# Moving the middle part of a three-way split from VectorE to ScalarE, and splitting a small transfer, in a two-layer transformer kernel

## Chip, cores and metric

The kernel runs on one core of one Trainium2 chip. The metric is device time in microseconds (us), the median over several runs; lower is better.

## What is computed

The input `x` has 16 sequences of 256 tokens with 256 features. Two layers follow each other, each added to its input:

```
# layer 0, conditioned on t = cond_256, for x of (16, 256, 256)
x = x + L0(x)
  L0(x) = h + swiglu(rms(h, t)),  h = x + attention(rms(x, t))      # 16 heads of 16, hidden 1024
  rms(x, t)    = (t @ gw.T + gb) * x * rsqrt(mean(x*x) + 1e-6) + (t @ bw.T + bb)
  swiglu(x)    = silu(x @ gate_w.T) * (x @ hid_w.T) @ out_w.T
# layer 1
x = x + L1(x, mask, cond_256)
  L1: q, k, v = x @ Wq.T, x @ Wk.T, x @ Wv.T
      scores  = q k^T / 4, set to -inf where mask is true, then softmax, then @ v
      out     = (...) @ Wo.T
      result  = out / rms(out) * rms_scale * (1 + sc) + shift       # shift, sc from silu(cond) @ Wc.T + bc
```

All of it is float32. The mask is one row repeated over the queries, and in these inputs it hides at least the first 128 keys, so layer 1 takes the short path that handles only the second half of the keys.

## The kernel before

**Precision.** TensorE multiplies float32 data as a high and a low part (`mm3`: high x high, high x low, low x high, lines 524 to 526). Queries and keys are split in three bf16 parts, high, middle and low, which are stacked in the contraction dimension of the scores (`PARTS` = 96 rows). Three more rows carry the negated maximum of each query, also in three bf16 parts, and one row the mask; so the scores come out with the maximum already taken off.

**Pipeline.** The program goes through steps `s`. In each step several sequences are worked on at once, each at another stage: N (norm of sequence s+3), A (Q and K projections, s+2), V and B1 (value projection, and scores for the maxima, s+1), B2 (scores, exponentials and values, s), C (division, output projection, s-1), C2 and C3 (the swiglu of layer 0, s-2 and s-3) and R (result of layer 1, s-2). Sequences 0 to 15 are layer 0, 16 to 31 are layer 1. A step with layer 0 in it takes about 40 us and is dominated by the swiglu; from s = 19 on only layer 1 is left, and a step takes about 17 us. These are called late steps here. Every step has 8 slots `g`, and each engine walks through the slots in an order written out by hand (the five functions `step`). Engines meet through semaphores only, so an engine that waits holds up all that stands behind it in its own order.

**The split of Q and K.** The projection lands in an accumulation bank of TensorE (`work`). ScalarE copies the bank to bf16: the high part (`query_high`, line 1098, and line 1142 for K). VectorE's `qk_split` subtracts it from the bank twice: once into bf16, which is the middle part (line 917, semaphore `q_mid` or `k_mid`), and once into the float32 tile `rest` (line 921), which also frees the bank (`work_free`). POOL's `low_q` (line 1227) subtracts the middle part from `rest` and gives the low part (`q_low`, `k_low`). SP then writes the three parts to memory in HBM (`write_parts`, line 412) and reads them back stacked by rows (`read_stack`, line 422), and `scores_for_max` of the next step waits for the landing (`stack_loaded`). The split of Q stands in slot `q_slot(L)`, that of K in the slot after it: slots 1 and 2 with layer 0, slots 0 and 1 in late steps.

**What stands around it.** In slot 2 ScalarE makes `oh`, the high part of the divided attention output, from the bank of `divide_out` (lines 669 and 1111). VectorE's `o_split` makes the low part `ol` (line 908), and TensorE's output projection (line 524 with `oh`) waits for it in slot 3. In late steps the normalizing of the result (`normalize`, line 952), ScalarE's `affine` on it (line 1085), the copy `y` of the projection (line 1155) and POOL's square `dg` of `y` (line 1284) for the mean squares follow. POOL's add of the residual to the result (line 1299, slot 5) gives `out_ready`, and SP's `store_result` (line 427) writes the result.

**The shift rows.** The maxima are transposed by TensorE (`shift_transpose`, line 725), copied by ScalarE to 24 partitions of `rows` (`shift_store`, line 1093), and moved by SP to three rows of the query stack (`rows_in`, line 468, one transfer of 12 KB): partition 8 r + h of `rows` goes to row `MASKED + r`, head h. `scores` waits for them in slots 0 and 4 (`shift_loaded`). The mask row (line 434) is moved in a like manner in two steps.

**SP's order in a step:** next x, `rows_in(1)`, write Q's parts, write K's parts, wait for both writes, `read_stack` half 0, `rows_in(0)`, `store_result`, `read_stack` half 1.

## Time and profile before

| what | value |
|---|---|
| median of three runs | 998.85 us (993.96 to 1000.62) |
| profiled execution, its own time | 1000.62 us |
| its span, first to last instruction | 998.6 us |
| mean granted TensorE clock | 0.965 |
| busy share: TensorE, VectorE, ScalarE, GpSimd (POOL) | 91%, 60%, 51%, 42% |
| a step with layer 0 (301.37 to 341.14) | 39.77 us |
| a late step (812.32 to 829.13) | 16.81 us |

How to read it: PE is TensorE's matmuls, PEld its weight loads, DVE VectorE, ACT ScalarE, SP the engine that issues transfers (SPq is its queue). A line of a timeline gives the start from the span's start, the duration, the engine, the line of the code, the operation and output<-inputs; what stands in brackets is how long the engine was idle before it and what ended that. The next instruction of an engine may start a little before the duration of the one before it is over, so the pitch of a row of passes is shorter than their duration.

### The profile page before, as it was taken

Reading aid. Unit: us, or ns where it says so; the run is one execution under the profiler, and the core shown is the slowest. Engines: PE = TensorE matmul, PEld = TensorE weight load, DVE = VectorE, ACT = ScalarE, POOL = GpSimd, SP = SyncE. Lnnn points to the kernel's source line nnn. Section 1 sums busy time; section 2 is a strip of 40 time slices with the busy share of each in tenths; the row PEclk is TensorE's granted clock in tenths of the full one; section 3 lists DMA queues with packets and bytes.
Section 4 is the critical chain, followed back from the end, with each engine's and each line's share of the span. In section 5 each row is a group of like instructions: output and inputs, shape, how many; then the busy total and the mean of one; then the engine's idle time right before and its main releaser. Section 6 shows DMA issues by size and latency. Waiting matters only on the chain.

```text
span 998.6 us, 24252 instructions
## 1 busy us (share of the span) xinstructions
PE 911.2 (91%) x8188; PEld 780.4 (78%) x8188; DVE 595.5 (60%) x1168; ACT 514.2 (51%) x1066; POOL 416.9 (42%) x633
## 2 busy tenths in 40 slices
PE   3578899999999999999999999999998999999884
PEld 3456688888988988889888898898987777777663
DVE  3466557566565575665755766645646666666541
ACT  2135545535455465454554654554545666666552
POOL 5323344434444434334443443444444545454512
PEclk9669999999999999999999999999999999999987
DMA  6555423322233223322332233234235767676711
GB/s 204 113 106 114 101 65 74 78 65 44 64 75 73 64 59 71 82 43 64 74 72 66 50 89 88 49 67 91 66 73 131 172 148 167 151 165 153 165 30 34
DMA packets 81725, 91.28 MB, mean 91 GB/s; under 512 B 6432, under 2 KB 68672, under 8 KB 81664
## 3 DMA queue, kind: packets, MB, share of 16 engines
q1 hardware_dynamic: 81664, 90.49, 39.6%
q8 instruction: 35, 0.57, 0.3%
q14 instruction: 26, 0.21, 0.1%
HBM read 60.30 MB, written 29.36 MB: 90 GB/s over the span
## 4 chain that ended last, share of the span: by engine, by line
PE 76%; DVE 7%; issue 6%; ACT 5%; DMA 3%; POOL 2%; SPq 1%; POOLq 0%; DVEq 0%; ACTq 0%
PE work L524 12%; PE work L526 11%; PE work L525 11%; PE pvps L621 8%; PE s2ps L605 7%; PE s1ps L582 6%; PE work L709 4%; PE work L655 3%; PE acc L524 2%; PE acc L525 2%; PE acc L526 2%; PE s1ps L567 2%; DMA stack<-scr 2%; PE work L669 1%; PE work L717 1%
## 5 line engine op out<-in xcount | busy, mean ns | idle before, releaser
L1056 ACT ACTIVATE E<-s2ps 128x512 f32<-128x512 f32 x384 | 213.9, 596 | 198.3 <-PE s2ps L605 138.3
L881 DVE TENSOR_REDUCE nmax<-s1ps 128x2 f32<-128x512 f32 x256 | 164.0, 683 | 31.5 <-PE s1ps L582 31.2
L524 PE MATMUL work<-xch,Gh 128*128 128x256 f32 x512 | 153.5, 300 | 0.0
L1322 POOL TENSOR_TENSOR hl<-hf,hh 128x256 fp32r<-128x256 f32 x128 | 94.7, 740 | 132.7 <-PE acc L526 77.8
L526 PE MATMUL work<-xch,Gl 128*128 128x256 f32 x512 | 146.3, 286 | 0.0
L525 PE MATMUL work<-xcl,Gh 128*128 128x256 f32 x512 | 146.2, 286 | 0.0
L960 DVE SCALAR_TENSOR_TENSOR th<-th,work 128x256 f32<-128x256 f32 x128 | 53.5, 418 | 150.9 <-ACT th L1074 150.6
L605 PE MATMUL s2ps<-stack 100*128 100x256 bf16 x768 | 128.0, 276 | 0.0
L874 DVE TENSOR_REDUCE nmax<-s1ps 128x4 f32<-128x512 f32 x128 | 85.5, 685 | 38.5 <-PE s1ps L567 38.4
L524 PEld LDWEIGHTS work<-xch,Gh 128*128 128x128 f32 x512 | 98.6, 193 | 8.0 <-issue 6.6
L621 PE MATMUL pvps<-E,vaug 128*32 128x256 f32 x1536 | 96.5, 384 | 6.3 <-ACT E L1056 4.0
L526 PEld LDWEIGHTS work<-xch,Gl 128*128 128x128 f32 x512 | 99.2, 194 | 0.0
L525 PEld LDWEIGHTS work<-xcl,Gh 128*128 128x128 f32 x512 | 99.0, 193 | 0.0
L582 PE MATMUL s1ps<-stack 96*128 96x256 bf16 x512 | 82.9, 283 | 8.6 <-DMA stack<-scr 5.0
L1227 POOL TENSOR_TENSOR qp<-rest,qp 128x512 bf16<-128x512 f32 x32 | 37.1, 1159 | 127.8 <-DVE rest L921 127.8
L1074 ACT ACTIVATE th<-work 128x256 f32<-128x256 f32 x128 | 49.0, 383 | 70.4 <-PE work L526 70.4
L524 PE MATMUL work<-xnh,Wh 128*128 128x256 f32 x256 | 79.5, 311 | 2.0 <-DVE rest L921 0.8
L1227 POOL TENSOR_TENSOR kp<-rest,kp 128x512 bf16<-128x512 f32 x32 | 37.1, 1159 | 104.2 <-DVE rest L921 81.6
L605 PEld LDWEIGHTS s2ps<-stack 100*128 100x128 bf16 x768 | 68.0, 98 | 10.8 <-issue 0.8
L621 PEld LDWEIGHTS pvps<-E,vaug 128*32 128x32 f32 x1536 | 43.5, 109 | 39.9 <-issue 9.1
L525 PE MATMUL work<-xnl,Wh 128*128 128x256 f32 x256 | 74.5, 291 | 0.0
L526 PE MATMUL work<-xnh,Wl 128*128 128x256 f32 x256 | 74.2, 290 | 0.0
(131 smaller groups left out, 2185.0 us busy)
## 6 DMA issues: line engine op xcount, KB each, us to landing
stack<-scr SPq DMA_DIRECT2D x64, 384.0 KB, 4.4
stack<-scr SPq DMA_DIRECT2D x64, 256.0 KB, 5.2
scr<-qp SPq DMA_DIRECT2D x64, 192.0 KB, 2.3
scr<-kp SPq DMA_DIRECT2D x64, 192.0 KB, 2.3
stack<-scr SPq DMA_DIRECT2D x64, 128.0 KB, 5.6
X<-xT SPq DMA_DIRECT2D x16, 256.0 KB, 4.6
yT<-crm SPq DMA_DIRECT2D x16, 256.0 KB, 2.3
E<-w_ffn SPq DMA_DIRECT2D x2, 1024.0 KB, 6.0
```

The source lines that it names most:

```text
L524: mm(out, lh, rh, start=first, stop=False, skip_group_check=True)
L525: mm(out, lh, rl, start=False, stop=False, skip_group_check=True)
L526: return mm(out, ll, rh, start=False, stop=last, skip_group_check=True)
L582: last = mm(bank[:, T * i:T * (i + 1)], qst[par][0:PARTS, h, P * qh:P * (qh + 1)], kst[par][0:PARTS, h, :], start=st.L["B1"] == 0, stop=Tr ...
L605: last = mm(bank[:, T * i:T * (i + 1)], kst[par][0:ROWS, h, P * kh:P * (kh + 1)], qst[par][0:ROWS, h, :], start=not add_mask, stop=True, s ...
L621: last = mm(pvps[32 * i:32 * (i + 1), T * (j % 2):T * (j % 2 + 1)], v_of[:, kh, h, :], E[:, exp_slot(layer, st.full, h // 2, kh), T * (h % ...
L874: v.tensor_reduce(nmax[:, g // 4, :, 2 * (g % 4):2 * (g % 4) + 2], s1ps[g % 2][:, :].rearrange("p (q h t) -> p q h t", q=2, h=2), AX_X, AL ...
L881: v.tensor_reduce(nmax[:, g // 4, qh, 2 * (g % 4):2 * (g % 4) + 2], s1ps[u % 2][:, :].rearrange("p (h t) -> p h t", h=2), AX_X, ALU.max, n ...
L960: v.scalar_tensor_tensor(th[:, i % 2, :], th[:, i % 2, :], 1.0, bank[:, 0:T], ALU.add, ALU.mult).then_inc(silu_ready, 1)
L1056: a.activation(E[:, exp_slot(st.L["B2"], st.full, g, kh), :], s2ps[g % 2 if short else u % 2][:, :], ACT.Exp, scale=SCORE_SCALE).then_inc( ...
L1227: p.tensor_tensor(parts[:, lo_at, :, :], rest[:, :, :], parts[:, 1, :, :], ALU.subtract).then_inc(low, 1)
L1322: p.tensor_tensor(hl[:, i % 2, :], hf[:, i % 2, :], hh[:, i % 2, :].bitcast(F32), ALU.subtract).then_inc(h_low, 1)
```

## The change

- `qk_split` on VectorE no longer writes the middle part. It makes only `rest`, one pass instead of two.
- ScalarE gets `middle`: a copy of `rest` to bf16, at the end of slot `q_slot(L)` for Q and of the slot after it for K. It waits for `work_free` of the bank, that is for `rest`. POOL's low part waits for the middle part only.
- `rows_in` issues three transfers of eight partitions each instead of one of 24; what waits for `shift_loaded` counts 48 instead of 16 for each.
- POOL's residual add of the result moves from slot 5 to slot 2, ahead of the square `dg`, and SP's `store_result` from behind `rows_in(0)` to ahead of it.

```diff
--- before.py
+++ after.py
@@ -465,8 +465,9 @@
                 def rows_in(half_):
                     after(sp, s2_full, rows_used[half_])
                     after(sp, *rows_made[half_])
-                    sp.dma_start(qst[par if half_ else 1 - par][MASKED:ROWS, 8 * half_:8 * half_ + 8, :],
-                                 nT).then_inc(shift_loaded[half_], 16)
+                    for r in range(3):
+                        sp.dma_start(qst[par if half_ else 1 - par][MASKED + r:MASKED + r + 1, 8 * half_:8 * half_ + 8, :],
+                                     rows[8 * r:8 * r + 8, :]).then_inc(shift_loaded[half_], 16)
 
                 def load_swap(slot):
                     m = SWAPS.get((st.s0, slot))
@@ -499,10 +500,10 @@
                     mask_row_in(st, 0)
                     read_stack(par, 0)
                 load_swap(6)
+                if L["R"] is not None:
+                    store_result(st.n(-2 - B), result_made)
                 if L["B1"] is not None:
                     rows_in(0)
-                if L["R"] is not None:
-                    store_result(st.n(-2 - B), result_made)
                 if L["A"] is not None:
                     if L["B2"] is not None:
                         after(sp, s2_full, heads_used[1])
@@ -587,7 +588,7 @@
             def scores(st, g):
                 n, par = st.n(0), st.par
                 if g in (0, 4):
-                    after(pe, shift_loaded[g // 4], 16 * (n + 1))
+                    after(pe, shift_loaded[g // 4], 48 * (n + 1))
                 short = st.L["B2"] == 1 and not st.full
                 for kh in key_halves(st.L["B2"], st.full):
                     u = 2 * g + kh
@@ -908,17 +909,15 @@
                 v.tensor_tensor(flat(ol[:, :, :]), bank[:, :], flat(oh[:, :, :]).bitcast(F32), ALU.subtract)\
                  .then_inc(free, 1)
 
-            def qk_split(st, use, parts, hi_at, high, mid):
+            def qk_split(st, use, parts, hi_at, high):
 
                 n = st.n(2)
                 bank, free = opened(st, use)
                 after(dve, high, n + 1)
-                hi = parts[:, hi_at, :, :].rearrange("p c t -> p (c t)")
-                v.tensor_tensor(parts[:, 1, :, :].rearrange("p c t -> p (c t)"), bank[:, :], hi, ALU.subtract)\
-                 .then_inc(mid, 1)
 
                 after(dve, k_low if use == "Q" else q_low, n if use == "Q" else n + 1)
-                v.tensor_tensor(flat(rest[:, :, :]), bank[:, :], hi, ALU.subtract).then_inc(free, 1)
+                v.tensor_tensor(flat(rest[:, :, :]), bank[:, :],
+                                parts[:, hi_at, :, :].rearrange("p c t -> p (c t)"), ALU.subtract).then_inc(free, 1)
 
             def attention_residual(st):
 
@@ -993,17 +992,17 @@
                             normalize(st, "bcN", nrm[:, :, :],
                                       X[:, bass.ds(n, 1), :, :].rearrange("p o c t -> p (o c) t"))
                     if g == 0 and L["A"] == 1:
-                        qk_split(st, "Q", qp, 0, q_high, q_mid)
+                        qk_split(st, "Q", qp, 0, q_high)
                     if L["B1"] is not None:
                         maxima(st, g)
                         if g in (3, 7):
                             clamp_maxima(st, g // 4)
                     if g == 1 and L["A"] == 0:
-                        qk_split(st, "Q", qp, 0, q_high, q_mid)
+                        qk_split(st, "Q", qp, 0, q_high)
                     if g == 3 and L["C"] == 0:
                         attention_residual(st)
                     if g == q_slot(L, 1):
-                        qk_split(st, "K", kp, 2, k_high, k_mid)
+                        qk_split(st, "K", kp, 2, k_high)
                     if (g == 7 and L["C"] == 1) or (g == 6 and (L["N"] == 0 or L["C"] == 0)):
                         diagonals(st)
                     if L["C2"] is not None:
@@ -1089,13 +1088,18 @@
 
             def shift_store(st, half_):
                 bank, free = opened(st, f"sh{half_}")
-                after(act, shift_loaded[1 - half_], 16 * (st.n(0) + half_))
+                after(act, shift_loaded[1 - half_], 48 * (st.n(0) + half_))
                 a.copy(nT, bank[0:24, 0:P].bitcast(BF16)).then_inc(free, 1)
 
             def query_high(st):
                 bank, _ = opened(st, "Q")
                 after(act, q_written, 32 * st.n(2))
                 a.copy(qp[:, 0, :, :].rearrange("p c t -> p (c t)"), bank[:, :]).then_inc(q_high, 1)
+
+            def middle(st, use, parts, mid):
+                b, k = st.bank(use)
+                after(act, work_free[b], k + 1)
+                a.copy(parts[:, 1, :, :], rest[:, :, :]).then_inc(mid, 1)
 
             def step(st):
                 L = st.L
@@ -1179,6 +1183,10 @@
                         b, k = st.bank(("K", "K", "V", "Wo")[m])
                         act.wait_ge(work_full[b], k + 1)
                         a.copy(Wh[:, m, :, :], nrm[:, :, :]).then_inc(swap_hi, 1)
+                    if g == q_slot(L):
+                        middle(st, "Q", qp, q_mid)
+                    if g == q_slot(L, 1):
+                        middle(st, "K", kp, k_mid)
                     if g == 5 and st.s0 in RAW_SPLIT:
                         raw_high(RAW_SPLIT[st.s0])
             def short():
@@ -1219,11 +1227,9 @@
                 pool.wait_ge(stack_ones, 3 * i + 1)
                 p.memset(kst[i][PARTS:MASKED, :, :].bitcast(F32), 0.0).then_inc(stack_ones, 1)
 
-            def low_q(st, use, parts, lo_at, mid, low):
+            def low_q(st, parts, hi_at, lo_at, mid, low):
                 n = st.n(2)
                 after(pool, mid, n + 1)
-                b, k = st.bank(use)
-                after(pool, work_free[b], k + 1)
                 p.tensor_tensor(parts[:, lo_at, :, :], rest[:, :, :], parts[:, 1, :, :],
                                 ALU.subtract).then_inc(low, 1)
 
@@ -1265,7 +1271,7 @@
                             stack_constants(i)
                         pool.wait_ge(stack_ones, 6)
                     if g == q_slot(L):
-                        low_q(st, "Q", qp, 2, q_mid, q_low)
+                        low_q(st, qp, 0, 2, q_mid, q_low)
                     if g == 2:
                         if L["N"] == 0:
                             n = st.n(3)
@@ -1273,7 +1279,11 @@
                             after(pool, n_lo, n)
                             p.tensor_tensor(nrm[:, :, :], xb(n), xb(n), ALU.mult).then_inc(sq_n, 1)
                     if g == q_slot(L, 1):
-                        low_q(st, "K", kp, 0, k_mid, k_low)
+                        low_q(st, kp, 2, 0, k_mid, k_low)
+                    if g == 2 and L["R"] is not None:
+                        n = st.n(-2)
+                        after(pool, c_affine, 2 * (n + 1))
+                        p.tensor_tensor(crm[:, :, :], crm[:, :, :], xb(n - B), ALU.add).then_inc(out_ready, 1)
                     if g == 3 and L["C"] is not None:
                         b, k = st.bank("Wo")
                         after(pool, work_free[b], k + 1)
@@ -1293,10 +1303,6 @@
                             after(pool, work_full[b], k + 1)
                         p.tensor_tensor(xnl[1 - st.par][:, :, :], xb(n - B),
                                         xnh[1 - st.par][:, :, :].bitcast(F32), ALU.subtract).then_inc(n_lo, 1)
-                    if g == 5 and L["R"] is not None:
-                        n = st.n(-2)
-                        after(pool, c_affine, 2 * (n + 1))
-                        p.tensor_tensor(crm[:, :, :], crm[:, :, :], xb(n - B), ALU.add).then_inc(out_ready, 1)
                     if g == ms_slot(L):
                         inverse_roots(st)
                     if g == 5:
```

## Rows read from the trace of the kernel before

**Rows 1.** The page, part 1: busy us, share of the span, instructions.

```profile
PE 911.2 (91%) x8188; PEld 780.4 (78%) x8188; DVE 595.5 (60%) x1168; ACT 514.2 (51%) x1066; POOL 416.9 (42%) x633
```

**Rows 2.** Stretches: us, busy PE, PEld, DVE, ACT, POOL, clock, DMA share, GB/s.

```profile
812.32:829.13 16.81, 15.50 (x158) 12.40 (x162) 10.95 (x23) 10.46 (x20) 8.45 (x15) 1.00 0.67 158
750.40:753.80 3.40, 2.13 (x15) 1.88 (x13) 2.66 (x5) 2.40 (x5) 0.14 (x1) 0.69 0.41 121
```

**Rows 3.** Waits, whole span: us in total, times, longest us.

```profile
PEld work L524 <- DVE ol L908: 17.8, 15, 1.7
PE work L669 <- DVE rest L921: 2.8, 7, 1.0
```

**Rows 4.** Weight loads: the wait in three of eleven steps, scores, stack.

```profile
769.73 0.19 PEld L524 LDWEIGHTS work<-oh,Wh 128*128 128x128 f32 x1 [1.19 <-DVE ol L908]
...
820.11 0.19 PEld L524 LDWEIGHTS work<-oh,Wh 128*128 128x128 f32 x1 [1.19 <-DVE ol L908]
...
830.25 0.16 PEld L605 LDWEIGHTS s2ps<-stack 100*128 100x128 bf16 x2
...
937.51 0.19 PEld L524 LDWEIGHTS work<-oh,Wh 128*128 128x128 f32 x1 [1.18 <-DVE ol L908]
...
947.82 0.34 PEld L567 LDWEIGHTS s1ps<-stack 97*128 97x128 bf16 x4 [1.63 <-DMA stack<-scr]
```

**Rows 5.** Timeline of VectorE, a late step: start us, us, instruction [idle before].

```profile
818.17 0.69 DVE L917 TENSOR_TENSOR kp<-work,kp 128x512 bf16<-128x512 f32 x1 [1.32 <-ACT kp L1142]
818.78 0.68 DVE L921 TENSOR_TENSOR rest<-work,kp 128x512 f32<-128x512 f32 x1
819.38 0.68 DVE L908 TENSOR_TENSOR ol<-work,oh 128x512 fp32r<-128x512 f32 x1
```

**Rows 6.** Timeline of ScalarE, the late step.

```profile
817.49 0.58 ACT L1142 CAST kp<-work 128x512 bf16<-128x512 f32 x1 [0.67 <-PE work L526]
818.36 0.58 ACT L1111 CAST oh<-work 128x512 fp32r<-128x512 f32 x1 [0.28 <-PE work L669]
818.85 0.60 ACT L1056 ACTIVATE E<-s2ps 128x512 f32<-128x512 f32 x1
```

**Rows 7.** Line 1175, a ScalarE copy from memory: ns min/median/max.

```profile
L1175 ACT CAST xnh<-nrm x16: 617/617/618, 24.4 to 561.6; 128x512 fp32r<-128x512 f32 x16
```

**Rows 8.** Timeline of POOL, the late step.

```profile
819.54 1.16 POOL L1227 TENSOR_TENSOR kp<-rest,kp 128x512 bf16<-128x512 f32 x1 [3.89 <-DVE rest L921]
823.36 1.04 POOL L1284 TENSOR_TENSOR dg<-y 128x512 f32<-128x512 f32 x1 [2.66 <-ACT y L1155]
...
826.75 1.27 POOL L1299 TENSOR_TENSOR crm<-crm,X 128x512 f32<-128x512 f32 x1
```

**Rows 9.** Timelines of VectorE and of weight loads, a layer 0 step.

```profile
368.36 0.68 DVE L921 TENSOR_TENSOR rest<-work,qp 128x512 f32<-128x512 f32 x1
...
369.16 0.42 PEld L669 LDWEIGHTS work<-ident,on 128*128 128x128 f32 x4 [0.35 <-issue]
```

**Rows 10.** The chain that ended last, in the fill: start us, us.

```profile
53.42 0.69 DVE kp L917
...
95.72 0.44 DVE qp L917
```

**Rows 11.** Timeline of SP's issues, the late step, and line 434, the mask row.

```profile
816.89 0.76 SPq L468 DMA_DIRECT2D stack<-rows  x1
...
823.50 1.27 SPq L422 DMA_DIRECT2D stack<-scr  x3
826.27 0.75 SPq L468 DMA_DIRECT2D stack<-rows  x1
...
L434 SPq DMA_DIRECT2D stack<-rows x4: 689/694/710, 615.6 to 670.5; - x4
```

**Rows 12.** The page, part 6: issue, count, KB each, us to landing.

```profile
stack<-scr SPq DMA_DIRECT2D x64, 128.0 KB, 5.6
...
yT<-crm SPq DMA_DIRECT2D x16, 256.0 KB, 2.3
```

## Prediction

> **What bounds the kernel now.** Read the table of busy time first. TensorE is busy 91% of the span and no other engine comes near it [rows 1], so the time moves only where TensorE has to wait longer or shorter. The stretches say how full it is by stage: one step of the late stage, where only layer 1 is left, takes 16.81 us and has TensorE busy for 15.50 us of them, so about 1.3 us of each such step is waiting [rows 2]. The list of waits then says for whom. The weight loads of the output projection (L524) wait 17.8 us in 15 places for VectorE's `ol` (L908), and the transposes of `divide_out` (L669) wait 2.8 us in 7 places for VectorE's `rest` (L921) [rows 3]. Both releasers stand right beside the instructions that the change touches. The weight loads show that the first wait is the same in every late step: 1.2 us, from 769.73 to 937.51 in eleven steps in a row [rows 4]. So one late step has to be walked through with a pencil, and I take the one from 812 to 829 us.
>
> **The late step as it is.** TensorE finishes the K projection, and ScalarE copies its high part at 817.49 to 818.07. VectorE makes the middle part from 818.17, `rest` from 818.78 and `ol` from 819.38 to 820.07 back to back [rows 5]. ScalarE makes `oh` at 818.36, in the shadow of VectorE's first two passes [rows 6]. TensorE's output projection starts 0.05 us after `ol` ends, at 820.11 [rows 4]. What binds is therefore VectorE's row of three passes, at a pitch of 0.61 us each.
>
> **Part 1: the middle part moves from VectorE to ScalarE.** It removes 64 passes of VectorE of 0.69 us and adds 64 copies on ScalarE. The trace has no ScalarE copy of 128x512 from memory into bf16. From below it is bounded by the K copy out of the accumulation bank, 0.58 us [rows 6], from above by the like-sized copy from memory, 0.617 us [rows 7]; I take 0.62, since the source lies in memory there too. Where does the copy stand? In a late step the K copy is the last thing that ScalarE does in slot 1, and `middle` comes behind it, ahead of `oh` in slot 2. ScalarE works in order, so `oh` now has to wait for a copy which itself waits for VectorE's `rest`. Step by step: `rest` takes the place of the middle pass, 818.17 to 818.85. From the end of one `rest` to POOL's start 0.08 us pass (819.46 to 819.54, [rows 5, 8]), so `middle` starts at 818.93. The next copy on ScalarE follows at its length less 0.09 us (`oh` of 0.58 starts at 818.36, its successor at 818.85), so `oh` runs from 819.46 to 820.04. `ol` follows 0.10 us later, as the middle pass follows the K copy now, and runs from 820.14 to 820.82. The projection starts at 820.87. That is 0.76 us later than 820.11, a new wait with `oh` as its cause, although VectorE has a pass less to do. Everything queued behind on ScalarE (an exponential, the two affine halves of the result, the copy of `y`) and on VectorE (`normalize` of the result) moves with it, and so do POOL's square `dg` and TensorE's mean squares; none of it gives the 0.76 us back, because all of it hangs on the same projection.
>
> This holds for the eleven late steps. In the last of them the loss is hidden: the step after it waits 1.63 us for the stack to land at 947.82 [rows 4], and that landing does not move, since POOL's low part of K would start at 818.93 + 0.62 + 0.07 = 819.62 against 819.54 now [rows 8]. The store of K's parts and the read of the stack therefore start within 0.1 us of their present times. So 10 x 0.76 = **+7.6 us**. The Q split of a late step costs nothing: its `middle` comes after the exponential of slot 0 on ScalarE, where ScalarE next waits for scores anyway, and `rest` is earlier. If that idle time were gone, the price would be another 0.53 us a step.
>
> **Where it gives.** In the steps with layer 0 the order on ScalarE is kinder: between the Q copy and `oh` stands a tanh, and `divide_out` on TensorE waits for the bank that `rest` frees. The step at 369 us shows it: `rest` runs from 368.36, the transposes start at 369.16 after a gap of 0.35 us [rows 9]. `rest` will end 0.6 us earlier, and `middle` runs while TensorE transposes. Of the 2.8 us that L669 waits for `rest` [rows 3] I take **-2.5 us**. In the fill of the pipeline, before TensorE is full, three splits lie on the chain that ended last; the first and the last of them are shown [rows 10]. Each loses a pitch of 0.6 us, 1.8 together, but in two of those steps the copy also holds up exponentials or `oh` on ScalarE. I take **-1.5 us**, with 0 and -1.8 as ends.
>
> **Part 2: one transfer of the shift rows becomes three.** Each issue now takes 0.75 us [rows 11]. The one transfer whose destination has the new shape (one row, eight heads) is the mask row, 0.694 us [rows 11]. Three of them take about 3 x 0.70 = 2.1 us of SP, 1.4 more, 64 times. For half 1, SP would run from 816.89 to 819.0 and then write Q's parts until about 819.9, before POOL is done with K's low part (819.62 and 1.16, so 820.8): hidden by that wait. For half 0, the rows are issued from 827.03 (826.27 plus the 0.76 us of part 1), the third starts at 828.45, and the scores of the next step read them. Landing of a small transfer is not listed for these rows; the nearest listed ones take from 2.3 us (the result's store) to 5.6 us (the stack's reads) [rows 12]. The upper end is too much here, since the scores start at 830.25 [rows 4], 3.98 us after the present issue. So the last row lands between 830.75 and 832.4, and the scores, moved by part 1, want it at 831.01. I take the short end, and 0 as cost, as the reads ahead of it in the queue were issued from 823.50 and will be done; with 3.98 us it would cost 1.4 us in each late step. The Trainium skill, *DMA: Bandwidth & Descriptors*, section *Rules for kernel authors*, speaks against this part: it advises one large transfer for many small ones and calls anything under 64 KB mostly overhead. The trace agrees as far as it goes, with 0.75 us for the issue of 12 KB [rows 11]. By that rule the sum would go the way of rival A, below, and by the rows alone it stays.
>
> **Part 3: the residual add and the result's store come earlier.** POOL's add of 1.27 us moves from 826.75 to slot 2, where POOL waits 2.66 us for the copy of `y` before `dg` [rows 8]. It waits for ScalarE's affine halves, whose end lies about as far ahead of `y` as the add is long, so at worst 0.1 us of it shows; I put 0. After `dg` POOL has 1.2 us less to do before the inverse roots, but their diagonals aren't wanted until slot 1 of the next step, so that gives nothing either. SP's store (0.42 us) is issued before the rows instead of after. Its wait for the add ends about when SP is free of the stack read at 824.8, so it should not hold up the rows, which are not made before 827.0.
>
> **The sum.** +7.6 - 2.5 - 1.5 = +3.6 us. The profiled execution took 1000.62 us (span 998.6 and 2.0 around it) and would take 1004.2. It is 1.8 us above the median of the three runs shown, 998.85, and the sum is an amount to add to either: 998.85 + 3.6 = **1002.5 us**.
>
> **Rivals.** *A, the rows come late.* The third transfer lands after the scores want it, held up by the stack's read and by the 256 KB store that now stands ahead of it. Against it: the present rows are issued 3.98 us before their use and no wait for them is listed. For it: by my sums the margin is only 0.26 us. It decides once a row lands more than 2.56 us after its issue. At 3.98 us it costs 1.42 us x 10, which gives 1016.7; halfway, 0.7 x 10, it gives 1009.5. *B, TensorE's clock drops.* One stretch of the trace, from 750.4 to 753.8, ran at a granted 0.69 instead of 1.00, that is partly at 1.2 instead of 2.4 GHz, and TensorE was busy for only 2.13 of its 3.40 us; the late step with its gap of 1.2 us kept 1.00 [rows 2]. With the gap at 2.0 us such stretches may appear in some late steps. At half rate 3.4 us of work take some 1.7 us longer; three or four of them give +6 and 1008.5. The Trainium skill, *TensorE: Matmul & The Clock Gate*, section *HAM oscillation — how this bites in real kernels*, tells of pauses of TensorE that put its clock back again and again; the trace agrees at 750 us and disagrees in the steps from 812 us on. *C, the copy hides.* `oh` isn't held up, because ScalarE's copy is much shorter than 0.62 us or fits ahead of it; then VectorE's missing pass lets the projection start 0.6 us earlier in ten steps: -6 - 2.5 - 1.5 gives 989. With half of it, no change of the late wait, 995. The order of the code speaks against it.
>
> **Chances and range.** Forecast 0.5 (1000 to 1005), A 0.15, B 0.15, C 0.2. From 993 to 1010 leaves out the far halves of A and C. Runs of this kernel differ by 0.7%, so about 1% is what a measurement can tell from no change: faster than 989 needs all of C, 0.07; slower than 1008.8 takes A or B in most of their width, 0.2; between them 0.73.
>
> **What the profile after would show.** The wait of L524 for `ol` at 1.9 to 2.0 us in late steps, with `ol` itself waiting for `oh` and `oh` standing right behind the new copy: right. The late step at 17.55 instead of 16.8 us. L669 without waits for `rest`. No wait of the scores for the rows, SP issues of 0.7 us; a wait there is A. Half-rate stretches between 770 and 940 us are B. A copy that starts before `rest` ends would be impossible; one that takes under 0.3 us, or a late wait no longer than 1.2 us, would make the forecast wrong.

## The result: 1.6% slower

The changed kernel takes **1010.58 us** in the median of four runs (1007.32 to 1014.01), the kernel before 996.44 us in the four runs beside it (993.96 to 1000.62). The ratio is **1.0163**, 95% interval [1.0126, 1.0201]. Forecast were 1002.5 us, a range from 993 to 1010, and a ratio inside 1%: the forecast was wrong, on the slow side. Sixteen later executions of the changed kernel have a median of 1013.7 us, and 105 of the kernel before have 999.5 us: a ratio of 1.014, inside the interval. The profiled execution after took 1008.46 us, its span is 1006.6 us and the mean granted clock 0.967 (before: 1000.62, 998.6 and 0.965). It is the third fastest of the 21 executions on record, and its clock is the highest of them (their median is 0.957), so its trace shows less of a loss of clock than most executions had.

The busy times of the page, part 1, after. VectorE has 25 us less than before, ScalarE 33 us more, TensorE 2 us less [rows 1]:

```profile
PE 909.2 (90%) x8188; PEld 780.6 (78%) x8188; DVE 570.3 (57%) x1104; ACT 547.5 (54%) x1130; POOL 415.2 (41%) x633
```

The list of waits after (us in total, times, longest). The wait for `ol` rose from 17.8 to 26.0 us [rows 3], the wait for `rest` fell from 2.8 to 0.4, and two lines are new: the scores wait for the rows.

```profile
PEld work L525 <- DVE ol L909: 26.0, 15, 1.9
DVE ol L909 <- ACT oh L1115: 22.0, 17, 2.6
PE s2ps L606 <- DMA stack<-rows: 2.0, 3, 1.5
PEld s2ps L606 <- DMA stack<-rows: 1.6, 4, 0.8
PE work L670 <- DVE rest L919: 0.4, 1, 0.4
```

The late step that answers to the one of [rows 4 to 6], in the timelines of VectorE, ScalarE, POOL and the weight loads (start, length, instruction, in brackets the idle time before it and its releaser; L1102 is `middle`, L1115 `oh`, L525 the projection):

```profile
820.11 0.69 DVE L919 TENSOR_TENSOR rest<-work,kp 128x512 f32<-128x512 f32 x1 [1.37 <-ACT kp L1146]
822.04 0.69 DVE L909 TENSOR_TENSOR ol<-work,oh 128x512 fp32r<-128x512 f32 x1 [1.24 <-ACT oh L1115]
...
819.43 0.59 ACT L1146 CAST kp<-work 128x512 bf16<-128x512 f32 x1 [0.55 <-PE work L527]
820.83 0.62 ACT L1102 CAST kp<-rest 128x512 bf16<-128x512 f32 x1 [0.81 <-DVE rest L919]
821.36 0.58 ACT L1115 CAST oh<-work 128x512 fp32r<-128x512 f32 x1
...
821.53 1.16 POOL L1233 TENSOR_TENSOR kp<-rest,kp 128x512 bf16<-128x512 f32 x1 [2.69 <-ACT kp L1102]
...
822.78 0.19 PEld L525 LDWEIGHTS work<-oh,Wh 128*128 128x128 f32 x1 [1.91 <-DVE ol L909]
```

From the start of `rest` (before: of the middle pass) to the start of the projection it is 822.78 - 820.11 = 2.67 us, before 820.11 - 818.17 = 1.94 [rows 4, 5]: 0.73 us later, and the reader sees why. VectorE stands idle for 1.24 us ahead of `ol`, since `oh` waits behind `middle`.

SP's issues in the same step. The rows take 2.05 us where one transfer took 0.75 [rows 11], and the store of `yT` (L427) now stands between the stack's read and them. Its own landing went from 2.3 us [rows 12] to 5.2:

```profile
825.50 1.27 SPq L422 DMA_DIRECT2D stack<-scr  x3
826.99 0.41 SPq L427 DMA_DIRECT2D yT<-crm  x1
829.04 2.05 SPq L469 DMA_DIRECT2D stack<-rows  x3
...
yT<-crm SPq DMA_DIRECT2D x16, 256.0 KB, 5.2
```

And this is what the scores see of it, at three late steps (weight loads after); no such wait was listed before, where the same loads came without one [rows 4]:

```profile
815.92 0.11 PEld L606 LDWEIGHTS s2ps<-stack 100*128 100x128 bf16 x2 [0.43 <-DMA stack<-rows]
...
850.61 0.11 PEld L606 LDWEIGHTS s2ps<-stack 100*128 100x128 bf16 x2 [0.20 <-DMA stack<-rows]
...
921.41 0.11 PEld L606 LDWEIGHTS s2ps<-stack 100*128 100x128 bf16 x2 [0.20 <-DMA stack<-rows]
```

So the profile confirms the order on ScalarE and shows some of rival A. Together that doesn't make 14 us. The experiments say where the rest is.

### The profile page after: what moved, and what is told of

It reads as the page before. It is cut to its first block, busy times and chain, and to the rows that moved or that the text cites. A ratio compares the mean times of both kernels' runs of the same rounds, so it can differ in the third digit from the quotient of the medians.

```text
span 1006.6 us, 24326 instructions
## 1 busy us (share of the span) xinstructions
PE 909.2 (90%) x8188; PEld 780.6 (78%) x8188; DVE 570.3 (57%) x1104; ACT 547.5 (54%) x1130; POOL 415.2 (41%) x633
## 3 DMA queue, kind: packets, MB, share of 16 engines
q1 hardware_dynamic: 83008, 90.50, 39.8%
## 4 chain that ended last, share of the span: by engine, by line
PE 73%; issue 8%; DVE 7%; ACT 5%; POOL 3%; DMA 1%; SPq 1%; POOLq 0%; DVEq 0%; ACTq 0%
PE work L525 11%; PE work L527 11%; PE work L526 11%; PE pvps L622 8%; PE s2ps L606 7%; PE s1ps L583 5%; PE work L710 4%; PE acc L525 3%; PE acc L526 2%; PE acc L527 2%; PE work L656 2%; PE s1ps L568 2%; PE work L718 1%; DVE rest L919 1%; DVE th L959 1%
## 5 line engine op out<-in xcount | busy, mean ns | idle before, releaser
L525 PE MATMUL work<-xch,Gh 128*128 128x256 f32 x512 | 154.5, 302 | 0.0
L525 PEld LDWEIGHTS work<-xch,Gh 128*128 128x128 f32 x512 | 99.3, 194 | 8.2 <-issue 6.6
L525 PE MATMUL work<-xnh,Wh 128*128 128x256 f32 x256 | 79.3, 310 | 1.4 <-issue 0.8
L525 PE MATMUL acc<-hh,Uh 128*128 128x256 f32 x256 | 74.2, 290 | 0.2
```

The costliest lines, as they stand in the source:

```text
L525: mm(out, lh, rh, start=first, stop=False, skip_group_check=True)
```

## The experiments

All were timed against the kernel before, in five rounds. Four kernels of a set ran on one chip: e1 to e4, e5 to e8, e9 to e12, e13 to e16. A thousandth of a ratio is 1.0 us. An interval reaches about 2.5 thousandths to either side, so a difference of two ratios is good to some 3.5 us. "Clock" is the mean granted clock, median over the runs; for the kernel before it was 0.965 to 0.968 in the four sets. All ratios are to the kernel before as it stands.

| run | what it is | median us | ratio [95%] | clock |
|---|---|---|---|---|
| after | the whole change | 1010.58 | 1.0163 [1.0126, 1.0201] | 0.960 |
| e1 | part 1 alone | 1009.90 | 1.0125 [1.0096, 1.0153] | 0.956 |
| e2 | part 2 alone | 1003.01 | 1.0060 [1.0034, 1.0086] | 0.963 |
| e3 | part 3 alone | 1002.39 | 1.0038 [1.0014, 1.0062] | 0.967 |
| e4 | the change, K's `middle` behind `oh` | 1023.17 | 1.0274 [1.0235, 1.0312] | 0.957 |
| e5 | parts 1 and 3 | 1010.14 | 1.0096 [1.0062, 1.0129] | 0.957 |
| e6 | part 1, late K on VectorE | 999.36 | 0.9986 [0.9960, 1.0012] | 0.961 |
| e7 | POOL's add early, no more | 1000.88 | 1.0014 [0.9989, 1.0040] | 0.965 |
| e8 | e1, late wait filled | 1005.67 | 1.0070 [1.0047, 1.0094] | 0.965 |
| e9 | before, wide mean squares | 992.79 | 0.9931 [0.9904, 0.9957] | 0.978 |
| e10 | the whole change, wide | 1004.24 | 1.0052 [1.0028, 1.0076] | 0.972 |
| e11 | e1, wide | 999.23 | 1.0000 [0.9980, 1.0019] | 0.972 |
| e12 | e6, wide, late wait filled | 990.15 | 0.9896 [0.9868, 0.9925] | 0.977 |
| e13 | e1, wide, late wait filled | 997.06 | 0.9965 [0.9944, 0.9986] | 0.979 |
| e14 | parts 1 and 2, wide | 1000.08 | 1.0009 [0.9986, 1.0031] | 0.974 |
| e15 | parts 1 and 3, wide | 1000.68 | 0.9999 [0.9979, 1.0019] | 0.972 |
| e16 | e6, wide | 989.77 | 0.9902 [0.9869, 0.9936] | 0.978 |

**e1: part 1 alone.** The diff of `rows_in` and its waits is undone, `store_result` stands behind `rows_in(0)` and POOL's add in slot 5, as before.

> Part 1 alone: ScalarE makes the middle parts, the rows stay one transfer, the residual add and the store stay where they were. Theory O (the copy stands ahead of oh, 0.76 us in each of eleven late steps, less what the layer 0 steps and the fill give back): L524's wait for ol at 1.9 to 2.0 us as in the changed kernel, late steps of 17.5 us, a span 4 to 8 us above before. Theory R (the three transfers cost most of it): the wait for ol is there, but the whole is within 4 us of before. Theory K (the clock falls because of the longer gap): more half-rate stretches between 770 and 940 us than before's none, and the whole 8 us or more above before.

Measured 1.0125, clock 0.956. The late wait is as forecast (26.0 us in 15 places, the same line as in the whole change), but part 1 costs 12.5 us, not 3.6. The clock moved with it.

**e2: part 2 alone.**

```diff
-                    sp.dma_start(qst[...][MASKED:ROWS, 8 * half_:8 * half_ + 8, :],
-                                 nT).then_inc(shift_loaded[half_], 16)
+                    for r in range(3):
+                        sp.dma_start(qst[...][MASKED + r:MASKED + r + 1, 8 * half_:8 * half_ + 8, :],
+                                     rows[8 * r:8 * r + 8, :]).then_inc(shift_loaded[half_], 16)
```

> Part 2 alone: three transfers of the shift rows, everything else as before. Theory O: late steps keep 16.8 us and the wait for ol of 1.2 us; the whole is within 2 us of before. Theory R: in late steps the scores wait for the rows, by 0.3 to 1.4 us a step in ten or eleven steps, so 4 to 14 us above before; since part 1 does not push the scores back here, the wait should be larger here than in the changed kernel.

Measured 1.0060. The three transfers aren't free: the view of the scores' tile, which counts waits of TensorE and its weight loads together (us, times), lists `DMA stack<-rows` with 2.6 us in 7 places, where the kernel before has no such line.

```profile
  DMA stack<-rows: 2.6, 7
```

The size is theory R's, but it isn't a small loss in each late step. In the profile of e2 nine of the eleven late steps take 16.5 to 17.0 us, as before, and two take 17.3 and 19.9 us (from one group of mean squares to the next).

**e3: part 3 alone.** `store_result` ahead of `rows_in(0)`, POOL's add from slot 5 to slot 2.

> Part 3 alone: the residual add in slot 2 and the store ahead of the shift rows. Theory O: no change, within 2 us. Theory R in its second form (the 256 KB store ahead of the rows delays them): the scores wait for the rows in late steps, 0.2 to 0.7 us each, 2 to 7 us above before.

Measured 1.0038, and the same view has twice the wait of e2:

```profile
  DMA stack<-rows: 5.6, 14
```

A 256 KB store ahead of a 12 KB transfer in SP's order delays the small one. By the trace's records of landings, which no view lists, the rows landed 3.7 to 4.9 us after their issue in the ten late steps, against 3.3 to 4.0 before. What there was of margin before (0.12 to 0.68 us between landing and use, worked out from the same records) is gone. Still, eight of the eleven late steps in the profile of e3 take no more than 16.8 us; the other three take 17.1 to 18.3.

**e4: K's `middle` behind `oh`.**

```diff
                     if g == q_slot(L, 1):
-                        middle(st, "K", kp, k_mid)
+                        if L["A"] == 0: middle(st, "K", kp, k_mid)
...
                         a.copy(flat(oh[:, :, :]), bank[:, :]).then_inc(o_high, 1)
+                    if g == 2 and L["A"] == 1:
+                        middle(st, "K", kp, k_mid)
```

> The whole change, with one instruction moved: in steps whose projection is of layer 1, ScalarE makes K's middle part behind oh instead of ahead of it. Theory O: the projection now waits less for ol than before, since VectorE has a pass less ahead of it: ol can start at once when oh is done, about 0.4 us earlier than in before, so the wait for ol is 0.8 us and the late steps are at most 16.5 us if nothing else binds; the whole is 0 to 8 us under before. Theory R: the gain at ol turns into a wait of the scores for the rows, since the step gets shorter and the rows do not come earlier; late steps stay at 16.8 us or above, and the whole is at or above before.

Measured 1.0274, the slowest of all. The late wait for `ol` did fall, from 26.0 to 13.9 us, and something worse came:

```profile
PEld work L525 <- DVE ol L909: 13.9, 15, 1.7
PE s2ps L606 <- DMA stack<-rows: 15.0, 12, 1.7
PEld s2ps L606 <- DMA stack<-rows: 11.3, 8, 1.8
```

Theory R of the expectation holds: the gain at `ol` turns into a wait for the rows. It isn't the late `middle` that does it. These are ScalarE, POOL and SP in a late step of e4:

```profile
828.93 0.58 ACT L1148 CAST kp<-work 128x512 bf16<-128x512 f32 x1 [1.24 <-PE work L527]
829.80 0.58 ACT L1115 CAST oh<-work 128x512 fp32r<-128x512 f32 x1 [0.28 <-PE work L670]
830.33 0.62 ACT L1102 CAST kp<-rest 128x512 bf16<-128x512 f32 x1
...
831.03 1.16 POOL L1235 TENSOR_TENSOR kp<-rest,kp 128x512 bf16<-128x512 f32 x1 [4.18 <-ACT kp L1102]
...
834.99 1.27 SPq L422 DMA_DIRECT2D stack<-scr  x3
836.47 0.41 SPq L427 DMA_DIRECT2D yT<-crm  x1
837.49 2.05 SPq L469 DMA_DIRECT2D stack<-rows  x3
```

`middle` starts 1.40 us after the copy of K and POOL's low part 2.10 us after it, exactly as in the changed kernel (819.43, 820.83 and 821.53 above): `middle` waits for `rest`, and until then `oh` fits in. The read of the stack stands 6.06 us behind the copy of K in e4, 6.07 in the changed kernel, the store 7.54 and 7.56. Only the rows are issued earlier, 8.56 us behind it instead of 9.61, and so closer behind the store. By the records of landings that doesn't help: in ten late steps of e4 the last row lands 13.6 to 15.5 us after the copy of K, in the same steps of the changed kernel 13.0 to 14.2 us (16.6 in one). The earlier projection only makes TensorE wait for the rows. e4 holds parts 2 and 3 as well. Whether `middle` behind `oh` gains where the rows are one transfer ahead of the store wasn't run, and it is the open question of this case.

**e5: part 2 undone.** `rows_in` as before, the rest of the change stays.

> The change with part 2 undone: the rows go in one transfer again, parts 1 and 3 stay. Theory R (part 2 and part 3 each make the rows late, and both end at the same wait of the scores, so that the second costs little once the first is there): part 3's store alone keeps the rows at the edge, the ratio to before stays at 1.015 to 1.017, as for the whole change. Theory S (the costs add): the whole change less the 0.6% of the rows alone, 1.010 to 1.012, and the waits of the scores for the rows are gone from the list. In both the wait of the projection for `ol` is 1.9 to 2.0 us in late steps, and the issue of the rows is one of 0.75 us.

Measured 1.0096: theory R falls, part 3 costs nothing measurable on top of part 1, and the same view lists only 1.2 us in 3 places of `DMA stack<-rows`.

**e6: part 1, but the middle of K in a late step stays with VectorE.**

```diff
-                        qk_split(st, "K", kp, 2, k_high)
+                        qk_split(st, "K", kp, 2, k_high, k_mid if L["A"] == 1 else None)
...
-                    if g == q_slot(L, 1):
+                    if g == q_slot(L, 1) and L["A"] == 0:
                         middle(st, "K", kp, k_mid)
```

> Part 1 alone, but the middle part of K in the steps with layer 1 alone stays a pass of VectorE; all other middles are copies of ScalarE. Theory O (the late cost is the copy ahead of `oh`): the late wait for `ol` is back at 1.2 us, the late step at 16.8 us, and of my sum only the gains are left, -2.5 and -1.5 us: ratio 0.995 to 0.998. Theory C (a good part of the 1.25% of part 1 is TensorE's clock, and the half-rate stretches between 110 and 750 us are set by the steps with layer 0, which this kernel shares with part 1 alone): the late steps are back, but the mean clock stays near 0.958 and the ratio at 1.002 to 1.006.

Measured 0.9986, between the two theories: the wait for `ol` is back at 18.4 us, and e6 stands 13.9 us below e1. But of the gain of 4 us only 1.4 show, with the clock at 0.961 and not 0.967.

**e7: POOL's add early, the store as before.**

> Part 3 without its store: POOL's add in slot 2, the store of the result behind the rows as before. Theory R (in part 3 it is the 256 KB store ahead of the rows that costs): ratio 0.999 to 1.001 and the rows land 3.3 to 4.1 us after their issue, as before. Rival (POOL's add ahead of the square holds up the mean squares or the low part of K): ratio 1.003 to 1.005, as for the whole of part 3.

Measured 1.0014, interval [0.9989, 1.0040], and no `DMA stack<-rows` in the view of the scores. It leans to theory R (the store is what costs in part 3) but the interval holds both.

**e8: the late wait filled.** Part 1 alone, and in `output_projection`:

```diff
+                bank, full = open_bank(st, "Wo")
+                if st.s0 >= 19:
+                    for _ in range(8):
+                        mm(bank[:, :].rearrange("p (h t) -> p h t", h=2), identb[:, :],
+                           msk[:, 0, :][:, None, :].to_broadcast([P, 2, T]),
+                           start=True, stop=True, skip_group_check=True)
                 b, k = st.bank("T2")
                 after(pe, work_free[b], k + 1)
-                bank, full = open_bank(st, "Wo")
                 project_T(bank, 3, oh, ol).then_inc(full, 1)
```

> Part 1 alone, and in the steps from 19 on TensorE makes eight products of 512 columns of a constant (about 0.21 us each, 1.7 us together) while it waits for `ol`; they go to the bank of the projection, which overwrites them. They change no order and fit the wait of 1.9 us. Theory C late (the longer wait is what lowers the clock): the half-rate stretches behind the waits at 858 and 991 us vanish, the mean clock rises from 0.956 to 0.961 or more, and the ratio falls from 1.0125 to 1.006 to 1.009. Theory C elsewhere (the lost clock lies in the steps with layer 0 and in the fill): clock 0.955 to 0.958 and ratio 1.011 to 1.014. If the eight take over 1.9 us the late step grows instead and the ratio goes over 1.014.

Measured 1.0070 against 1.0125 of e1: useless work in the wait gives back 5.5 us (the intervals hardly part; e13 below repeats it, smaller), and the clock rises to 0.965. The eight products take 1.89 us, and the projection (L524) starts where it did.

```profile
818.16 1.89 PE L689 MATMUL work<-msk,identb 128*128 128x512 bf16 x8
819.95 0.39 PE L524 MATMUL work<-oh,Wh 128*128 128x256 f32 x1
```

**e9: the kernel before with wide mean squares.** In the steps with layer 0 there is no gap in TensorE's work, and still the clock drops there. Two stretches of the kernel before, one behind the other (us, then busy time of PE, PEld, DVE, ACT, POOL, the clock, DMA share, GB/s):

```profile
222.60:226.00 3.40, 3.40 (x33) 3.19 (x32) 1.88 (x5) 0.70 (x3) 1.98 (x3) 1.00 0.00 0
226.00:229.40 3.40, 3.40 (x19) 3.18 (x18) 1.17 (x3) 1.96 (x6) 1.75 (x2) 0.50 0.01 4
```

TensorE is busy without a pause in both, and the second is granted 0.50, which is 1.2 of 2.4 GHz. But the first begins with the mean squares, sixteen products of one column each:

```profile
222.63 0.95 PE L709 MATMUL work<-mean,nrm 128*128 128x1 f32 x8
223.44 1.03 PE L709 MATMUL work<-mean,dg 128*128 128x1 f32 x8
```

The half-rate stretches of the kernel before between 180 and 560 us begin at 226.0, 267.0, 468.4 and 509.3 us, each 1.2 to 1.6 us behind the end of such a group. The other six groups of sixteen there are followed by a full clock. The edit, a column repeated 64 times:

```diff
-                            last = mm(bank[:, col + t:col + t + 1], src[...], mean1[:, :], ...)
+                            last = mm(bank[:, 64 * (col + t):64 * (col + t + 1)], src[...],
+                                      mean1[:, :].to_broadcast([P, 64]), ...)
...
-                v.tensor_scalar(var[:, c], bank[:, c], EPS, VAR_TOP, ALU.add, ALU.min).then_inc(free, 1)
+                v.tensor_scalar(var[:, c], bank[:, :].rearrange("p (k w) -> p k w", w=64)[:, c, 0],
+                                EPS, VAR_TOP, ALU.add, ALU.min).then_inc(free, 1)
```

> The kernel before, with one edit: each of the products of the mean squares (L709, 24 in most steps with both layers, 16 in the others with layer 0, one column each) has 64 equal columns, of which VectorE reads the first. In the profiles every half-rate stretch of 3.4 us between 180 and 560 us begins right behind such a group, and each adds 1.5 us to its step. Theory N (these groups of narrow products are what lowers the clock in the steps with layer 0): no such stretch is left, mean clock 0.974 to 0.980 instead of 0.968, ratio 0.992 to 0.995. Rival W (the stretches come from something else in that place, or the wider products take longer): clock 0.966 to 0.970 and ratio 1.000 to 1.006.

(A step has eight such products for each of its mean squares, so 8 or 16, not the 16 or 24 that stand there.) Measured 0.9931, clock 0.978. In the profile of e9 the same group is followed by a full clock, and so is all from 180 to 560 us. In 3.40 us TensorE now does 31 products where it did 19:

```profile
223.84:227.24 3.40, 3.40 (x32) 3.14 (x31) 1.83 (x5) 0.65 (x2) 1.95 (x3) 1.00 0.00 0
227.24:230.64 3.40, 3.40 (x31) 3.27 (x30) 2.10 (x5) 2.73 (x8) 1.79 (x2) 1.00 0.01 4
...
180.00:560.00 380.00, 373.78 (x3402) 330.73 (x3395) 240.35 (x463) 200.55 (x442) 158.87 (x231) 1.00 0.30 66
```

The wider product takes 276 ns for 249 (VectorE reads one column of it, as before), and a group of sixteen takes 1.90 us for 1.84. Theory N holds, and with it there is a ground on which the parts of the change can be told apart from this share of the clock.

**e10 to e12: the change, part 1, and the best guess on that ground.**

> The whole change with the same 64 columns. If the clock in the steps with layer 0 makes part of the 1.6%, this pair (against the wide kernel before) shows the change without it: clock 0.970 to 0.976; 1.007 to 1.010 of before as it stands, and 11 to 14 us above the wide kernel before. If it makes no part of it, the distance between the two wide kernels is the old one, 14 to 16 us.

> Part 1 alone with the 64 columns. By the terms of the prediction part 1 is +3.6 us, and by the late steps of the profiles (+0.6 to +0.8 each) +2.5 to +3.6. Theory C (the other 8 us of the measured 11 to 12 are clock, about 3 in the steps with layer 0 and 5 at the longer waits of the late steps and behind them): 8 to 10 us above the wide kernel before, ratio to before 1.002 to 1.005. If all of it were clock in the steps with layer 0: 3 to 5 us above the wide kernel before. If none: 11 to 12 us, and the ratio 1.006 or more.

> The version to which the runs point: the middles on ScalarE except that of K in the steps with layer 1 alone, rows in one transfer, add and store late, the 64 columns, and three products of 512 columns (0.6 us) in the late wait for `ol`, which fit the 0.6 us between the end of `rest` and the end of `ol`. Theory: the gains of part 1 (-2.5 and -1.5 us) on top of the wide kernel before, so 0.988 to 0.991 of before, and clock 0.975 or more. Rival (the filling delays the projection by up to 0.2 us in eleven steps): 0.991 to 0.994, with the wait for `ol` gone from the list and the late step at 16.9 to 17.0 us.

e10 stands 1004.24 - 992.79 = 11.5 us above e9, e11 6.4 us, both on the same chip. So 4 to 5 of the 16 us of the whole change are clock in the steps with layer 0 (2 to 3 of 14 us, by its sixteen later executions). e12 is **990.15 us, ratio 0.9896 [0.9868, 0.9925]**: faster than both kernels. Most of that is e9's. The 2.6 us below e9 fit the gains of part 1 without its late copy, but are no more than the 3.5 us to which such a difference is good. e10 and e11 came out lower than I expected (1.0052 for 1.007 to 1.010, and 6.4 us above e9 for 8 to 10), so more of the loss lies in the steps with layer 0 than I thought.

**e13 to e16: the shares one by one.**

> Part 1 alone with the 64 columns and the eight products of 512 columns in the late wait, so with both of the clock's shares taken away as far as I can. If the order on ScalarE is worth what I summed (+7.6 - 2.5 - 1.5), it stands 3 to 4 us above the wide kernel before (ratio to before 0.9965 to 0.998). If the late clock is not what cost the rest, it stays with part 1 wide, at 0.999 to 1.001; if my +7.6 was too high by a half, 0.993.

> Parts 1 and 2 with the 64 columns. If the 5 us between part 1 and the whole (both with 64 columns) come from the three transfers, ratio to before 1.004 to 1.006; if from the store, 1.000 to 1.002 (part 1 wide was 1.000).

> Parts 1 and 3 with the 64 columns. From the run with one transfer, which came out at 1.0096 against 1.0125 for part 1 alone, the store costs nothing once part 1 has moved everything by 0.76 us: ratio 0.999 to 1.001. If it costs here what it cost alone, 1.003 to 1.005.

> The best version without its three filling products. By my terms -2.5 and -1.5 us against the wide kernel before, so 0.989 to 0.990, and the filling then did nothing. If the filling made part of the gain, 0.991 to 0.993.

e13: 0.9965, which is 3.4 us above e9 (good to some 3.5 us), as my sum for part 1 has it. Its late wait for `ol` is filled (us, times, longest; 26.0 us in e1):

```profile
PEld work L524 <- DVE ol L913: 4.2, 12, 0.4
```

e14 and e15 came out at 1.0009 and 0.9999 against 1.0000 of e11, but e10, which has both parts 2 and 3, at 1.0052. Neither costs anything measurable on top of part 1; together they cost 5 us. The same view of the scores' tile, for e14, e15 and e10 in this order (no such line for e11):

```profile
  DMA stack<-rows: 1.1, 3
```

```profile
  DMA stack<-rows: 0.6, 2
```

```profile
  DMA stack<-rows: 5.6, 6
```

e16 at 0.9902 shows that filling adds nothing measurable where the wait is short (e12: 0.9896).

## Why the prediction was wrong, by its own steps

The sum went wrong at what it put at nothing: TensorE's clock, which was rival B, and parts 2 and 3 together, which were rival A. Part 1 by its own terms came out as summed.

**The copy ahead of `oh`, +7.6: right in mechanism, about 1.3 us too large.** e13 less e16 is the late K copy alone, both clocks aside: 0.9965 - 0.9902 = 0.0063, or 6.3 us. Order, place and number of steps are as forecast: `middle` 0.62 us, `oh` right behind it, `ol` waiting for `oh`, eleven waits of 1.84 to 1.91 us instead of 1.19 [rows 4]. The start of the projection moved by 0.73 us in the step shown, forecast 0.76, and by 0.65 in every second step, where the wait is 1.84. The steps grew by nearly as much. From one step's first scores to the next, e9 and then e11, 16.81 and 17.53 us in one step (and 16.80 and 17.39 in the one after):

```profile
844.18 0.15 PEld L605 LDWEIGHTS s2ps<-stack 100*128 100x128 bf16 x2
...
860.99 0.16 PEld L605 LDWEIGHTS s2ps<-stack 100*128 100x128 bf16 x2
```

```profile
842.06 0.16 PEld L605 LDWEIGHTS s2ps<-stack 100*128 100x128 bf16 x2
...
859.59 0.16 PEld L605 LDWEIGHTS s2ps<-stack 100*128 100x128 bf16 x2
```

**What it gives, -2.5 and -1.5: about 3.** e16 less e9 is -0.0029, or 2.9 us, within what the intervals allow of 4.0. The waits of the transposes for `rest` are all but gone (0.4 us for 2.8 in e11, 1.0 in e16), and a step with layer 0 takes 39.67 us in e11 where e9 takes 39.85 and 40.0 by turns: 0.25 us in each step, ten steps, 2.5 us. For the fill little is left, then; the first scores of step 0 come at 67.34 us before, 67.07 in e11, 66.89 in e9.

So **part 1 without the clock is +3.4 us** (e13 less e9), where the sum of my terms for it was +3.6. Terms that missed by 1.3 and 1.1 us made up for each other, and that the two sums agree so well is in part luck.

**Rival B, put at 0 in the sum, is the first step that failed.** I gave it 0.15 and some 6 us, and looked for it in late steps only. It has two shares. *At the longer late wait*: e11 less e13, 3.5 us (e1 less e8, 5.5 us). The profile of the whole change shows one such stretch, right behind a wait of 1.91 us, where the projection itself runs at half rate:

```profile
858.50:861.90 3.40, 3.40 (x19) 3.40 (x18) 1.05 (x3) 2.03 (x4) 2.20 (x2) 0.51 0.55 146
```

The other profiles bear it out. Between 770 and 945 us a half-rate stretch begins 0.6 to 1.0 us behind the end of such a wait, once or twice in each of the seven kernels whose late waits are 1.84 to 1.91 us and not filled (the whole change, e1, e5, e10, e11, e14, e15), nine times in all. None stands behind it in the seven kernels whose waits are 1.2 us or in the three with a filled one (e8, e12, e13). The step with such a stretch takes 18.6 us instead of 17.4.

*In the steps with layer 0*: here I had not looked, since TensorE is busy all the time there. The whole change loses 1.0163 - 1.0052 = 11.1 us by it, the kernel before 6.9 (1 - 0.9931), so it adds 4.2 us (2.0 with the 1.014 of the later executions); for part 1 alone it adds 12.5 - 6.9 = 5.6. Each such stretch makes its step 1.5 us longer (before, a step with one takes 41.3 to 41.5 us, one without 39.8 to 39.95). The profiles count them: from 120 to 560 us there are 2 to 4 in the four kernels without part 1 (before, e2, e3, e7; 3.0 in the mean), 5 to 7 in the six with it (5.7 in the mean), and none in the eight with wide products. 2.7 stretches of 1.5 us are 4.0 us. Why part 1 has more of them isn't settled. They follow the mean squares in each of the kernels and the wide products remove them from each, so place and cause are shown; but why the same group is followed by a drop in some steps and not in others, no run here tells. In the profiles of e1 and e6 they stand in five steps in a row, 41.0 us apart, in the kernel before twice in two. What changed is the length of the step, 39.6 instead of 39.8 to 39.95 us without them. That the gain in the steps with layer 0 was itself what brings more drops is a guess.

The Trainium skill, *TensorE: Matmul & The Clock Gate*, section *HAM oscillation — how this bites in real kernels*, tells of pauses of TensorE that put its clock back. The first share is of this kind, with waits of 1.9 us, and filling them raised the clock (e8: 0.965 for 0.956). The second share isn't: the stretch ahead of the drop has TensorE busy for 3.40 of 3.40 us.

**Parts 2 and 3, each 0: right one by one on top of part 1, wrong together.** This is rival A, to which I gave 0.15, and the second step that failed. The sum had a margin of 0.26 us, from a third transfer that lands 2.3 us after its issue, the price of the result's store [rows 12], and from reads that "will be done". In an ordinary late step that is nearly right. By the records of landings, the third transfer of the whole change lands 1.8 to 2.9 us after its issue in ten of the eleven late steps, 0.04 to 0.5 us before the scores take it, and apart from the one with the half-rate stretch these steps are no longer than those of e11. The step that failed is the reads being done. In the step from 777.7 us of the profile after, the read of the stack was issued 5.0 us behind the write of K's parts instead of 2.8, the store and the rows stood close behind it, the last row took 4.9 us to land, and it is 20.70 us from scores to scores instead of 17.4. e10 has two such steps, each with a half-rate stretch behind the waits, of 20.9 us each from one group of mean squares to the next (17.4 and 17.5 in its ordinary steps), and this is TensorE in the first of them:

```profile
791.28 0.39 PE L568 MATMUL s1ps<-stack 97*128 97x128 bf16 x4 [0.59 <-DMA stack<-scr]
793.16 0.49 PE L606 MATMUL s2ps<-stack 100*128 100x256 bf16 x2 [1.49 <-DMA stack<-rows]
```

What delays the read in such a step isn't settled. The third late step is the one that varies in most kernels: 18.2 to 20.9 us in the five with three transfers (e2, e4, e10, e14 and the whole change), 16.7 to 18.3 in the others, one profile each. The error was to weigh part 2 with the queue as it was before, and part 3 with the rows as they were before: 1.3 us more of issue and a 256 KB store ahead use the same margin. Each alone fits into what part 1 has opened (e14, e15: +0.9 and -0.1 us), both do not (e10: +5.2). On the kernel before, where part 1 has not put the scores off by 0.7 us, each alone is enough (e2 +6.0, e3 +3.8 us, of which e2's clock of 0.963 is a part).

The Trainium skill, *DMA: Bandwidth & Descriptors*, section *Rules for kernel authors*, which I had weighed and set aside by the rows, was the better guide with its warning of many small transfers: here they took 2.05 us of issue for 12 KB instead of 0.75.

**The account.** Whole change less before: +16.3 us. Part 1 by its terms +3.4, the clock at the late wait +3.5, parts 2 and 3 together +5.2, the clock in the steps with layer 0 +4.2. The four add up because they are differences along one chain of runs (e9, e13, e11, e10, after), each good to some 3.5 us; the order of size among them is not shown. With the later executions the whole is +14 us and the last term 2. Rivals A and B came in together, and the range allowed for one of them.

**Rival C** is excluded: the copy takes 0.62 us and none of the eleven late waits is 1.2 us or shorter.

## What to carry to other kernels

Before a pass goes to the engine that has time, see what stands behind it in that engine's order and who waits for that: the engine's share of busy time says nothing about it. A pass that waits for another engine anyway can stand behind one that is ready without coming later itself (`middle` in e4). Two edits that draw on one margin are to be priced together, the way they'll stand in the queue. And where a tensor engine is busy nearly all the time, read the granted clock in every stage, not only where there are gaps: here one line was worth 6.9 us, more than the change gained anywhere.

## What the hardware showed that I had not expected

- Sixteen one-column products in a row, with no gap before or after them, were followed by a half-rate stretch of TensorE in four of ten steps, seven of ten in e1. Repeating the column 64 times took 276 instead of 249 ns a product, 0.06 us a group, and lifted the mean granted clock from 0.967 to 0.978.
- Filling a wait of 1.9 us with products nobody reads made the kernel 5.5 us faster (e8 against e1), and 3.5 us where the one-column groups were gone (e13 against e11).
- An issue of one row with eight heads of a transfer takes SP 0.64 to 0.69 us, nearly as long as that of all three rows (0.75), and a 256 KB store ahead in the same order moved the landing of a 12 KB transfer from 3.3 to 4.0 us to 3.7 to 4.9 us.
- A copy of ScalarE of 128x512 from f32 in memory to bf16 takes 0.62 us and lets the next one start 0.53 us after it.
